# A sequence LSTM whose steps are written out, with the layer norm and the running sums placed inside the steps and four zero matmuls per step

### What is the reference?

```python
x_proj = jnp.einsum('btd,gd->btg', x, W_ih) + b_ih + b_hh
def step(carry, xp):
    h, c = carry
    gates = xp + h @ W_hh.T
    i, f, g, o = jnp.split(gates, 4, axis=-1)
    c = jax.nn.sigmoid(f) * c + jax.nn.sigmoid(i) * jnp.tanh(g)
    h = jax.nn.sigmoid(o) * jnp.tanh(c)
    return ((h, c), h)
_, hs = jax.lax.scan(step, (h0, c0), jnp.swapaxes(x_proj, 0, 1))
```

### Which lines change?

The three stages become one block. All 512 steps are written out without a loop, in chunks of 16. Before the first step only the first 128 times of each row are normalised and transposed; the other 48 tiles are normalised by three VectorE parts spread over six steps, with a single transpose on TensorE and a copy on ScalarE in the sixth. The logits of a finished chunk are made in the steps of the next one, and its masked sums are VectorE instructions after the hidden state in later steps, which write over `seq`. A step has four zero matmuls, three where it does a transpose or a logits matmul, and none in the last chunk. After the last step come the last chunk's sums, and for each row one matmul with 512 columns and four with 128 columns, then one addition to `X`.

```diff
-FILLERS = 5
-CHUNK = N // B
+CHUNK = 16
 PIECE = 8
+FILLERS = 4
+LN_EVERY = 6
...
-                with eng.Fori(0, last) as j:
-                    two(j * (2 * CHUNK), True)
-                two(last * 2 * CHUNK, False)
...
-                        if more:
-                            piece(t - s + CHUNK, s, 1 - par)
-                        fill(FILLERS, s, 1 - par)
...
-                    for n in range(32):
-                        piece(0, n, 0)
-                    fill(16, 31, 0)
-                    chunks(pe, step)
...
+                def logits(e, n):
+                    k, half = n // 2, n % 2
+                    t0 = e * CHUNK + half * PIECE + 1
+                    ins = pe.matmul(LG[:, n * P:(n + 1) * P], wrep[:, k, :], seq[:, t0:t0 + PIECE, :],
+                                    start=True, stop=True)
...
+                for k in range(T):
+                    pe.wait_ge(z_ready, k + 1)
+                    for i in range(T):
+                        ins = pe.transpose(bank[k][:, i * P:(i + 1) * P], z0[k][:, i, :], res["ident"][:, :])
+                    ins.then_inc(z_turned, 1)
...
+                for n in range(16):
+                    piece(0, n)
+                for t in range(N):
+                    c, s = t // CHUNK, t % CHUNK
+                    par, cols = c % 2, (s * B, (s + 1) * B)
+                    pe.wait_ge(h_done, t + 1)
+                    pe.matmul(gate(par, 0, *cols), res["W_hhT"][:, 0:D], seq[:, t, :],
+                              start=False, stop=True, skip_group_check=True)
...
+                    extra = 0
+                    if t % LN_EVERY == 5 and t // LN_EVERY < UNITS:
+                        pe.wait_ge(z_ready, T + t // LN_EVERY + 1)
+                        pe.transpose(TR[:, 0:P], z[:, :], res["ident"][:, :]).then_inc(z_turned, 1)
+                        extra = 1
+                    if c + 1 < NCH:
...
+                        piece(c + 1, s)
+                    if c and 1 <= s <= 4:
+                        logits(c - 1, s - 1)
+                        extra = 1
+                    if c + 1 < NCH:
+                        fill(c + 1, s, FILLERS - extra)
+
+                pe.wait_ge(h_done, N + 1)
+                for n in range(4):
+                    logits(NCH - 1, n)
...
+                for b in range(B):
+                    if b >= 4:
+                        pe.wait_ge(x_done, b - 3)
+                    o = bank[b % 4]
+                    pe.matmul(o, res["ident"][0:B, b:b + 1].broadcast_to([B, P]), lastT[:, :].unsqueeze(1).broadcast_to([B, T, D]),
+                              start=True, stop=False, skip_group_check=True)
+                    for i in range(T):
+                        ins = pe.matmul(o[:, i * P:(i + 1) * P], seq[:, i * P + 1:(i + 1) * P + 1, b],
+                                        res["ident"][:, :], start=False, stop=True, skip_group_check=True)
+                    ins.then_inc(out_ready, 1)
...
+                # ScalarE, in step t, after tanh_c:
+                    if t % LN_EVERY == 5 and t // LN_EVERY < UNITS:
...
+                        a.activation(seq[:, i * P + 1:(i + 1) * P + 1, b], TR[:, 0:P], ACT.Copy)\
+                            .then_inc(seq_ready, 1)
+                    if c and s == 5:
+                        first_logit(c - 1)
...
+                # VectorE, in step t, after the hidden state:
+                    if t // LN_EVERY < UNITS and t % LN_EVERY in (0, 2, 4):
+                        unit(t // LN_EVERY, t % LN_EVERY // 2)
+                    if c and s >= 7 and s % 2:
+                        sums_of(c - 1, (s - 7) // 2)
+                    if c > 1 and s == 1:
+                        sums_of(c - 2, 5)
+                sums_of(NCH - 2, 5)
+                for k in range(6):
+                    sums_of(NCH - 1, k)
...
+                for b in range(B):
+                    v.wait_ge(out_ready, b + 1)
+                    v.scalar_tensor_tensor(out=X[:, b, :, :], in0=bank[b % 4].rearrange("p (t d) -> p t d", t=T),
+                                           scalar=2.0, in1=X[:, b, :, :], op0=ALU.mult, op1=ALU.add)\
+                        .then_inc(x_done, 1)
```

More of the change, by code:

```diff
@@ L1385, in _ @@
                 run_pairs(g, front, main)
-CHUNK = N // B
+CHUNK = 16
 PIECE = 8
+FILLERS = 4
+LN_EVERY = 6
 def lstm(nc, res, X):
+    NCH = N // CHUNK
+    UNITS = (T - 1) * B
+    SUMS = 6
     with Stage(nc) as ctx:
-        G = res["psum"][:, :, :].rearrange("p (a g) n -> p a g n", a=2)
+        bank = res["bank"]
         sb = lambda n, s: ctx.enter_context(nc.sbuf_tensor("l_" + n, s, F32))
-        c = lambda n, **k: Count(ctx, nc, "l_" + n, **k)
+        sem = lambda n: ctx.sem("l_" + n)
+        IF, GB, OB = bank[0:2], bank[2:4], bank[4:6]
+        LG, TR = bank[6], bank[7]
@@ L1402, in lstm @@
         seq = sb("seq", [P, N + 1, B])
[L1403 to L1453, removed]
@@ L1456, in lstm @@
[L1456 to L1476, removed]
-                with eng.Fori(0, last) as j:
-                    two(j * (2 * CHUNK), True)
-                two(last * 2 * CHUNK, False)
[L1481 to L1513, removed]
-                        if more:
-                            piece(t - s + CHUNK, s, 1 - par)
-                        fill(FILLERS, s, 1 - par)
-                    pe.wait_ge(started, 4)
-                    for n in range(32):
-                        piece(0, n, 0)
-                    fill(16, 31, 0)
-                    chunks(pe, step)
[L1524 to L1548, removed]
-                        v.wait_ge(if_g_done, t + 1)
-                        v.tensor_tensor(prods[:, :, :], sig_if[:, :, :], gc[:, :, :], ALU.mult)\
-                            .then_inc(prods_done, 1)
-                        v.wait_ge(prods_done, t + 1)
-                        v.tensor_tensor(gc[:, 1, :], prods[:, 0, :], prods[:, 1, :], ALU.add)\
-                            .then_inc(c_done, 1)
-                        v.wait_ge(tanh_c_done, t + 1)
-                        v.tensor_tensor(seq[:, t + 1, :], sig_o[:, :], tanh_c[:, :], ALU.mult)\
-                            .then_inc(h_done, 1)
-                    chunks(v, step)
@@ new lines, in lstm @@
+        st, mv, ve, rstd = sb("st", [P, T, 6]), sb("mv", [P, T, 2]), sb("ve", [P, T]), sb("rstd", [P, T])
+        sts, mvs, ves, rstds = ([sb(f"{n}{k}", s) for k in range(T)] for n, s in (
+            ("st", [P, T, 6]), ("mv", [P, T, 2]), ("ve", [P, T]), ("rstd", [P, T])))
+        z0 = [res["front_z"][0][:, :, :], res["front_z"][1][:, :, :],
+              res["front_zF"][0][:, :].rearrange("p (t d) -> p t d", t=T),
+              res["front_zF"][1][:, :].rearrange("p (t d) -> p t d", t=T)]
@@ new lines, in lstm @@
+        z = sb("z", [P, D])
+        ones, zeros, b_sum = sb("ones", [1, PIECE * B]), sb("zeros", [P, P]), sb("b_sum", [1, 4 * D])
+        sig_if, gc = sb("sig_if", [P, 2, B]), sb("gc", [P, 2, B])
+        prods, sig_o, tanh_c = sb("prods", [P, 2, B]), sb("sig_o", [P, B]), sb("tanh_c", [P, B])
+        wrep, keep = sb("wrep", [P, 2, P]), sb("keep", [P, B, CHUNK])
+        l0, g = sb("l0", [P, CHUNK, B]), sb("g", [P, CHUNK, B])
+        w, part, inc = (sb(n, [P, B, CHUNK]) for n in ("w", "part", "inc"))
@@ new lines, in lstm @@
+        fw_half, diff_half, bw_half = (sb(n, [P, 1]) for n in ("fw_half", "diff_half", "bw_half"))
+        last, lastT = sb("last", [P, B]), sb("lastT", [B, D])
+        const_set, started = sem("const_set"), sem("started")
+        stats, moments, eps_added, rstd_ready = sem("stats"), sem("moments"), sem("eps_added"), sem("rstd")
+        z_ready, z_turned, seq_ready = sem("z_ready"), sem("z_turned"), sem("seq_ready")
+        i_f_ready, g_ready, o_ready = sem("i_f_ready"), sem("g_ready"), sem("o_ready")
@@ new lines, in lstm @@
+        if_g_done, tanh_c_done = sem("if_g_done"), sem("tanh_c_done")
+        prods_done, c_done, h_done = sem("prods_done"), sem("c_done"), sem("h_done")
+        logits_ready, l0_ready, sums = sem("logits_ready"), sem("l0_ready"), sem("sums")
+        last_turned, lastT_ready = sem("last_turned"), sem("lastT_ready")
+        out_ready, x_done = sem("out_ready"), sem("x_done")
+        steps_of = lambda e: seq[:, e * CHUNK + 1:(e + 1) * CHUNK + 1, :]
+        by_batch = lambda a: a.rearrange("p t b -> p b t")
@@ new lines, in lstm, with _, gate, piece @@
+        with nc.Block() as block:
+            @block.tensor
+            def _(pe):
+                def gate(par, n, c0, c1):
+                    if n < 2:
+                        return IF[par][:, n * CHUNK * B + c0:n * CHUNK * B + c1]
+                    return (GB, OB)[n - 2][par][:, c0:c1]
+                def piece(c, n):
+                    which, k, kind = n // 4, n % 4 // 2, n % 2
+                    o = gate(c % 2, which, k * P, (k + 1) * P)
+                    cols = slice(which * D, (which + 1) * D)
+                    if kind == 0:
```

(183 more changed lines are left out.)

80 lines of the change are left out of this document (removed).

### Where does the old version spend its time?

One profiled execution on the slowest core, in us unless ns is written; L12 is line 12 of the kernel. 1 busy time (PEld: TensorE's weight loads), 2 busy tenths in 40 slices (PEclk: granted clock), 3 DMA queues, 4 the chain that ended last, 5 costly groups with the idle time before them and its releaser, 6 DMA issues. The chain is left out here.

```text
span 5313.9 us, 91150 instructions
## 1 busy us (share of the span) xinstructions
PE 4847.4 (91%) x31154; PEld 3995.4 (75%) x31154; DVE 2474.3 (47%) x8988; ACT 2014.2 (38%) x5306; POOL 306.4 (6%) x446
## 2 busy tenths in 40 slices
PE   8899988888999889999999996999967769999999
PEld 5688865566777779999999982777734438888888
DVE  3355568676555532222222236444445555555555
ACT  1244434443333323333333333555545553333332
POOL 1000000110000000000000000000022220000000
PEclk9999999999999979999999997999978889999999
DMA  4000000000000000000000000000000000000000
GB/s 137 1 0 0 0 1 0 0 0 1 0 0 0 0 1 2 2 2 1 2 2 2 1 1 0 0 0 0 0 1 0 0 0 5 4 4 4 6 4 7
DMA packets 31715, 25.66 MB, mean 5 GB/s; under 512 B 4250, under 2 KB 28882, under 8 KB 30932
## 3 DMA queue, kind: packets, MB, share of 16 engines
q1 hardware_dynamic: 30052, 20.94, 1.3%
q10 hardware_dynamic: 1392, 1.38, 0.1%
HBM read 18.12 MB, written 4.19 MB: 4 GB/s over the span
## 5 line engine op out<-in xcount | busy, mean ns | idle before, releaser
L704 PEld LDWEIGHTS psum<-r_L_W,m_hF 128*128 128x128 f32 (+1 forms) x6144 | 762.8, 191 | 110.6 <-issue 46.4
L704 PE MATMUL psum<-r_L_W,m_hF 128*128 128x128 f32 (+1 forms) x6144 | 774.1, 276 | 12.3 <-ACT m_hF L765 12.3
L1501 PE MATMUL psum<-r_W_ihT,l_zeros 128*128 128x128 f32 x5152 | 697.6, 283 | 0.0
L1501 PEld LDWEIGHTS psum<-r_W_ihT,l_zeros 128*128 128x128 f32 x5152 | 626.5, 195 | 29.0
L1508 PE MATMUL psum<-l_seq,r_W_hhT 128*128 (+1 forms) x4096 | 508.3, 256 | 10.4 <-issue 10.4
L1508 PEld LDWEIGHTS psum<-l_seq,r_W_hhT 128*128 128x128 f32 x4096 | 501.9, 193 | 11.8 <-issue 11.5
L193 PE MATMUL psum<-m_z_high,m_W_high 128*128 128x512 f32 (+1 forms) x1024 | 437.9, 428 | 28.8 <-DVE m_W_low L831 15.1
L760 ACT ACTIVATE m_gate<-psum 128x512 f32<-128x512 f32 (+1 forms) x384 | 229.2, 597 | 618.6 <-PE psum L193 617.1
L1550 DVE TENSOR_TENSOR l_prods<-l_sig_if,l_gc 128x32 f32<-128x32 f32 x512 | 98.6, 193 | 783.7 <-ACT l_gc L1531 783.7
L862 DVE SCALAR_TENSOR_TENSOR m_acc<-psum,m_c,m_acc 128x128 f32<-128x128 f32 x1344 | 378.5, 344 | 177.1 <-PE psum L704 171.2
L809 DVE TENSOR_TENSOR m_hF<-psum,m_gate 128x512 f32<-128x512 f32 (+1 forms) x384 | 262.6, 689 | 390.3 <-ACT m_gate L760 386.3
(11 more groups left out here) (263 smaller groups left out, 7595.1 us busy)
## 6 DMA issues: line engine op xcount, KB each, us to landing
r_X<-in_x SPq DMA_DIRECT2D x16, 256.0 KB, 4.3
out_x<-r_X SPq DMA_DIRECT2D x16, 256.0 KB, 2.3
r_L_W<-in_L_w1T SPq DMA_DIRECT2D x1, 1364.0 KB
r_L_W<-in_L_w3T SPq DMA_DIRECT2D x1, 1364.0 KB
r_adj_t<-in_adj_t ACTq DMA_DIRECT2D x1, 1024.0 KB, 6.2
r_L_W<-in_L_w2T SPq DMA_DIRECT2D x8, 128.0 KB
r_WihT<-in_WihT SPq DMA_DIRECT2D x1, 1024.0 KB
r_WhhT<-in_WhhT SPq DMA_DIRECT2D x1, 1024.0 KB
```

Source lines behind the costliest of these rows:

```text
L704: ins = pe.matmul(Y[e % 2][:, t * P:(t + 1) * P], hF[e % 2 * C + j][0:size, t * P:(t + 1) * P], w["W2"][0:size, e, j, :], start=(j == 0), ...
L1501: pe.matmul(G[:, par, s // 8, s % 8 // 2 * P:(s % 8 // 2 + 1) * P], zeros[:, :], res["W_ihT"][:, 0:P], start=False, stop=False, skip_group ...
```

### How fast was the old version?

| what | value |
|---|---|
| median of 3 runs | 5361.52 us (5351.27 to 5361.82) |
| profiled execution, its own time | 5315.73 us |
| span of the profiled execution | 5313.9 us |
| TensorE matmul busy | 4847.4 us (91%) |
| VectorE busy | 2474.3 us (47%) |
| ScalarE busy | 2014.2 us (38%) |
| mean granted TensorE clock | 0.956 of full speed |
| steps 1919.20 to 3017.50 us: TensorE matmul busy | 1087.92 us of 1098.30 |
| the same stretch: VectorE, ScalarE busy | 242.84 us, 349.33 us |

### What was predicted before the run?

The prediction took the steps as bound by a ring of TensorE, ScalarE, VectorE and TensorE again. From 5361.5 us it took 128 (steps), 38 (ahead) and 61 (behind), giving about 5135 us, range 5080 to 5195.

### Faster or slower?

New time over old: 1.1204, so slower.

The changed kernel takes 5998.52 us (median of 4 runs, 5998.21 to 5999.78) against 5356.4 us of the kernel before in the same comparison. The ratio is 1.1204, with a 95% interval of 1.118 to 1.1228: it is 12% slower. The prediction was 5135 us.

A forecast was written before the change was run, and what follows sets the result against it.

The forecast's parts named there:

- The step that failed: At the first steps: without 16 warming fillers, the first few run at clock 0.50 and give back about 8 us.
- What a step is worth at full clock: In the 512 steps: one filler less takes 0.24 us off 2.43; 2.18 us taken per step, about 128 us saved.
- Work hidden in the steps: In the steps: norm, copy and sums go into idle VectorE and ScalarE time; transposes and logits replace a filler.
- the chain itself: In each step: the dependence chain through TensorE, ScalarE, VectorE and TensorE again needs 2.08 us without loop address computation.
- Ahead of the steps: Norm and first chunk before the first gate load: 73 us becomes 27; gain 38 us after about 8 given back.
- Behind the steps: Sums after the last step: 118 us becomes 57, a gain of 61 us, with about 10 us of chain and 16 rows.
- The way it was thought to get slower: In the steps: late straight-line code or added work in the chain costs 0.45 us each, ending near 5370 us; slower 0.03.

### Why was the prediction wrong?

The prediction was 5135 us and faster; the kernel took 5998.5 us and was 12% slower. The main cause is TensorE's clock: with four zero matmuls per step it was granted 0.50 (1.2 GHz) from the first step to the last, though TensorE's records have no gap before the last 16 steps, and the 512 steps took 2037.4 us instead of 1243.5. The fifth zero matmul per step, put back with nothing else changed, brought the clock to 1.00 (2.4 GHz) and the time to 5195.6 us. Taking the fifth zero matmul out of the old kernel, with nothing else changed, brought the clock to 0.50 and the time from 5340.1 to 6119.3 us. That is the same cause shown from both sides; these are single runs, and the effect is near 800 us in each. With five zero matmuls in every step, the last 16 too, the changed kernel took 5185.3 us (median of 4 runs) against 5331.3 of the old one, so the rest of the change does pay.

- **The step that failed.** The prediction saw the clock at 0.50 ahead of the steps and said that "the first few steps run at it and give back about 8 us". It took for granted that TensorE would come to full clock by itself and keep it. It did neither: with sixteen zero matmuls put back ahead of the first step, the clock rose to 1.00, fell again after about 30 us, and the kernel took 5978.5 us. The mis-sized term is the steps: 3.98 us each, where the prediction had 2.18, which is 921 us over 512 steps.
- **What a step is worth at full clock** was right. The prediction took two passes of 0.12 us off 2.43 us and said 2.18 us. In the 30 us in which steps with four zero matmuls ran at 1.00, six of them took 12.93 us, 2.155 us each.
- **Work hidden in the steps** was right. Norm, copies and sums lie in idle time of VectorE and ScalarE. With five zero matmuls, two successive steps with such work took 4.76 us, 2.38 us each, no more than the old kernel's 2.43 us with loop turns. The prediction put the chain itself at 2.08 us; with zero matmuls in the last 16 steps too, those steps, with sums but no piece, took 2.01 us, so the chain needs no more than that.
- **Ahead of the steps** the prediction had a gain of 46 us, before it took those 8 us off; 49.6 us were measured.
- **Behind the steps** 57 us were forecast and 72.3 us measured. The prediction estimated 1.9 us for a batch row at full clock and twice that at half, said that the clock may have fallen there, and took a figure in between. The clock was 0.50 for all 16 rows, 4.03 us each, and stayed so when the last steps were run at 1.00. No run had these rows at full clock.
- **The way it was thought to get slower**, late straight-line code or a longer chain, did not happen: TensorE's records are gap-free up to the last 16 steps, so no code came late, and with five zero matmuls and all the added work the steps at full clock took 2.37 us on average (482 steps from 1916.0 to 3057.9 us).

What misled was the reading of a step's zero matmuls as load alone. The price of one, 0.24 us, was in the trace of the old kernel; their use was there too: after a pause of the old loop the clock fell to 0.50 and came back within about 7 us of ordinary steps with five zero matmuls. The old kernel has no steps with four. Counting passes (a matmul of 32-bit floats is two) would not have told it either: the old kernel's last 32 steps, with five zero matmuls and without a piece of the input projection, are 18 passes each and held 1.00, and steps with four zero matmuls and a piece are 18 passes and did not. What tells the two apart is open.

The Trainium skill, "TensorE: Matmul & The Clock Gate", Part 1, says that "the default state is throttled, and activity releases the throttle". The trace agrees in part: the clock fell after a pause of 1.86 us in the old loop, though not after the pause of 1.83 us one turn before, and rose in a dense run of zero matmuls. The same page's section "Loop structure matters more than you think" gives dense matmuls as what keeps the clock. Here the measurement decides otherwise: with the dense run of zero matmuls put back, the clock fell from 1.00 at about 1908 us, amid steps that kept TensorE busy for 2.00 of every 2 us by the records, and was then 0.50 with 700.00 of 700 us busy.

### What carries over to other kernels?

Where a kernel carries matmuls that compute nothing, find out what the granted clock does without them before pricing them as load: take one away alone and read the clock row, not the busy share. A gap-free TensorE at half clock looks like a saturated one; compare the duration of a pass with the same pass elsewhere (1.83 us for the weight loads of eight zero passes in the changed kernel, 1.20 us for those of ten in the old one). And when a change takes matmuls away, what that does to the clock is a term of the sum: here it cost 921 us over the forecast, where the matmul taken away was to save 128.

### What did the runs show of the hardware beside that?

The layers behind this one, which the change does not touch, got 18.8 us shorter. In the chain that ended last, the kernel before has six pauses of 2.99 to 3.06 us in its last mixture stage, in which no engine waited for anything that the profile shows. The first and the last:

```profile
4508.75 3.02 issue
...
5087.44 3.06 issue
```

The six add up to 18.15 us. They are at the same places of that stage when only the zero matmuls of the old kernel are reduced, and gone in all the kernels with all steps written out, whose code lies elsewhere. Why is open.

Dense matmuls do not always raise the clock: 62 us of gap-free row matmuls behind the steps (16 contraction rows by 512 columns, then 128 by 128) stayed at 0.50 when the last steps had run at 1.00, while 16 zero matmuls of 128 by 128 ahead of the first step raised it in a few us.
